# Attention and expert layer on one core: a reordered turn, a fourth small bank, six x halves, and squared norms refined on VectorE alone

**Trace summary.** The page is one execution under the profiler, slowest core; times in us unless marked ns, Lnnn a source line. Parts: engine busy times, 40 slices in busy tenths (PEclk is TensorE's granted clock), DMA queues, the critical chain, the costliest instruction groups (busy, mean ns, idle before and its releaser), DMA issues.

```text
span 1443.7 us, 38151 instructions
## 1 busy us (share of the span) xinstructions
PE 1250.0 (87%) x14334; PEld 994.5 (69%) x14334; DVE 819.6 (57%) x1910; ACT 662.9 (46%) x1140; POOL 763.1 (53%) x692
## 2 busy tenths in 40 slices
PE   4787777878787887754999999999999999999997
PEld 2555445455555554532878888888888888888886
DVE  6795867777786968682534444344444444344442
ACT  3776657677576766741323233332323333332322
POOL 3445445565455454673355555565555555565553
PEclk9888888888888878966999999999999999999999
DMA  4032333132323323325964444444444444344451
GB/s 156 28 107 89 118 88 119 30 129 76 107 75 89 118 75 118 119 72 171 279 167 73 80 75 73 71 75 78 75 75 76 79 75 78 68 78 74 78 78 15
DMA packets 156139, 133.73 MB, mean 93 GB/s; under 512 B 93825, under 2 KB 144258, under 8 KB 154946
## 3 DMA queue, kind: packets, MB, share of 16 engines
q1 hardware_dynamic: 122338, 95.58, 23.2%
q0 software_dynamic: 33632, 35.71, 15.6%
HBM read 61.83 MB, written 52.61 MB: 79 GB/s over the span
## 4 chain that ended last, share of the span: by engine, by line
PE 63%; DVE 16%; ACT 9%; DMA 5%; issue 4%; POOL 3%; SPq 0%; DVEq 0%; ACTq 0%; POOLq 0%
PE bank L948 26%; PE bank L964 25%; DMA area<-in_x_dram 3%; DVE area L1332 2%; DVE area L1218 2%; ACT area L512 2%; PE bank L825 2%; PE bank L732 2%; PE bank L811 2%; DVE area L1198 2%; PE bank L741 1%; ACT area L514 1%; ACT area L582 1%; ACT area L565 1%; ACT area L577 1%
## 5 line engine op out<-in xcount | busy, mean ns | idle before, releaser
L948 PE MATMUL bank<-area 128*128 128x256 f16 x3408 | 387.7, 274 | 18.7 <-DMA area<-xg 15.7
L964 PE MATMUL bank<-area 128*128 x3408 | 383.5, 273 | 0.0
L948 PEld LDWEIGHTS bank<-area 128*128 x3408 | 335.2, 98 | 60.1 <-issue 19.5
L1474 DVE TENSOR_SCALAR area<-area 128x512 f16<-128x512 f32 x284 | 128.5, 452 | 423.1 <-ACT area L639 414.3
L964 PEld LDWEIGHTS bank<-area 128*128 128x128 f16 x3408 | 333.3, 98 | 38.8
L1142 POOL DMA_INDIRECT out_dram<-area,mt x142 | 228.5, 1609 | 240.2 <-ACT area L649 213.7
L639 ACT ACTIVATE area<-bank 128x512 f32<-128x512 f32 x284 | 169.5, 597 | 190.0 <-PE bank L948 189.0
L649 ACT ACTIVATE area<-bank,mt 128x256 f32<-128x256 f32 x142 | 59.5, 470 | 329.5 <-PE bank L964 329.5
L1476 DVE SCALAR_TENSOR_TENSOR area<-area 128x512 f16<-128x512 f32 x284 | 196.7, 693 | 9.8
L1050 POOL DMA_INDIRECT slot_table<-area x128 | 136.7, 1068 | 121.3 <-DVE dump_f L1311 78.7
L1135 POOL DMA_INDIRECT xg<-xn_split,mt x142 | 143.5, 1010 | 44.7 <-issue 43.0
(11 more groups left out here) (178 smaller groups left out, 1499.1 us busy)
## 6 DMA issues: line engine op xcount, KB each, us to landing
area<-in_w_dram SPq DMA_DIRECT2D x32, 512.0 KB, 6.3
experts_split<-area SPq DMA_DIRECT2D x32, 512.0 KB, 4.3
area<-experts_split SPq DMA_DIRECT2D x8, 2048.0 KB, 8.0
area<-in_x_dram SPq DMA_DIRECT2D x16, 512.0 KB, 5.9
xn_split<-area SPq DMA_DIRECT2D x16, 512.0 KB, 3.0
out_dram<-area SPq DMA_DIRECT2D x32, 256.0 KB, 2.7
xg<-xn_split,mt POOLq DMA_INDIRECT x142, 2.9
area<-xg SPq DMA_TRANSPOSE x142
```

The lines of the kernel that those rows point to most:

```text
L948: mm = nc.tensor.matmul(big[j][:, i2 * TS:(i2 + 1) * TS], we[:, bass.ds(e * EXPERT + (k * 2048 + wl * 1024 + c * P), P)], moe_xT[t % XT][: ...
L964: mm = nc.tensor.matmul(yb[:, a * D:(a + 1) * D], hT[u % 2][:, c, hl, a * P:(a + 1) * P], we[:, bass.ds(e * EXPERT + off, D)], start=(c == ...
L1474: v.tensor_scalar(hT[u % 2][:, 2 * j:2 * j + 2, 0, :], h32[j], H_SCALE, None, ALU.mult).then_inc(mh_step, 1)
```

**Timings so far.**

| What | Value |
|---|---|
| median time | 1439.71 us |
| profiled execution: its own time / its span | 1445.27 us / 1443.7 us |
| TensorE busy | 1250.0 us (87%) |
| VectorE busy | 819.6 us (57%) |
| ScalarE busy | 662.9 us (46%) |
| GpSimd busy | 763.1 us (53%) |
| mean granted TensorE clock | 0.914 of full speed |
| of it, 200 to 270 us / 620 to 1443 us | 0.83 / 0.97 |
| VectorE busy, 200 to 270 us | 53.48 us of 70 |
| TensorE busy, 200 to 270 us | 52.88 us of 70 |

**Computes.**

```python
# x: [8, 1024, 256]; 16 heads of 16, 64 features; 8 experts, top 2, capacity int(1.25 * 8192 * 2 / 8) + 1
def _spherical_features(x, projection):
    x_norm = x / (jnp.linalg.norm(x, axis=-1, keepdims=True) + 1e-08)
    proj = jnp.einsum('bhsd,hfd->bhsf', x_norm, projection)
    return jax.nn.relu(proj) + YAT_EPS
...
Q, K, V = heads(x @ Wq + bq), heads(x @ Wk + bk), heads(x @ Wv + bv)
Qp, Kp = _spherical_features(Q, projection), _spherical_features(K, projection)
KV = jnp.einsum('bhsf,bhsd->bhfd', Kp, V)
QKV = jnp.einsum('bhsf,bhfd->bhsd', Qp, KV)
normalizer = jnp.einsum('bhsf,bhf->bhs', Qp, jnp.sum(Kp, axis=2))[..., None]
out = QKV / jnp.maximum(normalizer, 1e-06)       # then @ Wo + bo
...
probs = jax.nn.softmax(xf @ router_w.T, axis=-1)  # top 2, ranked per expert, kept below the capacity
h = jax.nn.silu(jnp.einsum('ech,ehf->ecf', buf, w1))
out_buf = jnp.einsum('ecf,efh->ech', h, w2)       # gathered back, weighted, + x
...
xn = _layernorm(x, axis=-1)
x = x + attention(xn, ...) + ffn(xn, ...)
```

**Modification.** The key features of token groups 0 and 1 of batch b + 1 move from the start of a turn to the end of the one before, on TensorE and ScalarE. The former key-value bank becomes a fourth small bank too: seven named uses take it one at a time, the other small uses keep a ring of three. There are six x halves, and both x loads of a turn are issued at its start; the normalised rows share memory with the squares. The refinement of the squared norms of half 1 moves from GpSimd to VectorE, in the ten operations that half 0 already used there (and one copy in, two for the guess). The low parts of the expert weights move from GpSimd to VectorE, and ScalarE no longer makes a separate scaling pass over those weights. Several smaller steps change their place in the queues.

```diff
-HALVES = 5
+HALVES = 6
+SIDE = ("kvT", "cn", "nrm0", "nrmT0", "out0", "nrm1", "nrmT1")
+RINGS = {side: [u for u in SEQ if (u[1] in SIDE) == side] for side in (False, True)}
-    return n % SMALL_BANKS, SEQ[n - SMALL_BANKS] if n >= SMALL_BANKS else None
+    return SMALL_BANKS if side else n % SMALL_BANKS, RINGS[side][n - depth] if n >= depth else None
-        small = [bank[0], bank[1], bank[6]]
+        small = [bank[0], bank[1], bank[6], bank[7]]
-        xn = view([HT, D], F32)
+        xn = sq.rearrange("p a b c -> p (a b c)").rearrange("p (h t d) -> p h t d", h=2, t=HT)
...
             if body and x_next:
                 x_load(sp, b + 2, 0)
+                x_load(sp, b + 2, 1)
...
-            nc.scalar.activation(w_raw[c % 2], w_raw[c % 2], ACT.Copy, scale=R_SCALE).then_inc(w_scaled, 1)
-            hold(act, w_scaled, e * 4 + c + 1)
-            nc.scalar.activation(w_st[c % 2][:, 0, :], w_raw[c % 2], ACT.Copy).then_inc(w_hi, 1)
+            nc.scalar.activation(w_st[c % 2][:, 0, :], w_raw[c % 2], ACT.Copy, scale=R_SCALE).then_inc(w_hi, 1)
...
         def pe_turn(pe, b, phase):
-            k_features(pe, b, 0)
             for g in range(1, NT // 2):
-                k_features(pe, b, g)
+                if g > 1:
+                    k_features(pe, b, g)
...
+            square_sums(pe, phase, b + 1, 1)
+            v_project(pe, phase, b + 1, HT)
+            v_project(pe, phase, b + 1, HT + 1)
+            square_turn(pe, phase, b + 1, 1)
+            k_features(pe, b + 1, 0)
+            o_project(pe, phase, b, 1)
+            v_project(pe, phase, b + 1, HT + 2)
+            v_project(pe, phase, b + 1, HT + 3)
+            k_features(pe, b + 1, 1)
...
-        def w_low(pool, e, c):
-            nc.gpsimd.tensor_tensor(w_st[c % 2][:, 1, :], w_raw[c % 2], w_st[c % 2][:, 0, :], ALU.subtract).then_inc(w_lo, 1)
+        def w_low(dve, e, c):
+            v.scalar_tensor_tensor(w_st[c % 2][:, 1, :], w_raw[c % 2], R_SCALE, w_st[c % 2][:, 0, :],
+                                   ALU.mult, ALU.subtract).then_inc(w_lo, 1)
-        def norm_refine(pool, b, half):
...
         def dve_turn(dve, b, phase, first=False):
             choose(dve, b)
-            v_over_norm(dve, b, 1, cha)
             if body:
                 normalise_rows(dve, b + 1, 0)
+                normalise_rows(dve, b + 1, 1)
...
+            w_low(dve, b, 0)
+            w_low(dve, b, 1)
+            if body:
                 norms(dve, phase, b + 1, 0)
-                v_over_norm(dve, b + 1, 0, chp)
             o_low(dve, b, 1)
             if body:
                 qk_halves(dve, b + 1, 1, 0, 4)
             out_drain(dve, phase, b, 0, first)
-            if body and b + 2 < B:
-                row_sums(dve, b + 2)
-                row_factors(dve, b + 2)
+            if body:
+                v_over_norm(dve, b + 1, 0, chp)
+                if b + 2 < B:
+                    row_sums(dve, b + 2)
+                norms(dve, phase, b + 1, 1)
+            w_low(dve, b, 2)
             out_drain(dve, phase, b, 1, first)
-            if body:
-                norms(dve, phase, b + 1, 1)
+            w_low(dve, b, 3)
+            if body:
+                if b + 2 < B:
+                    row_factors(dve, b + 2)
+                v_over_norm(dve, b + 1, 1, chp)
```

More of the change, by code:

```diff
@@ L61, in attn @@
     return [("attn", n) for n in names]
-BODY = (attn("rank", "vsum", "kvT") + prep("xT0", "xT1") + attn("cn", "ab0", "ab1", "ab2", "ab3") + prep("xT2", "xT3")
-        + attn("ab4", "ab5", "ab6", "ab7") + prep("v0", "v1", "nrm0", "v2", "nrmT0", "v3") + attn("oT0", "oT1", "out0", "out1")
-        + attn("oT2", "oT3") + prep("v4", "v5") + attn("out2", "out3") + prep("v6", "nrm1", "v7", "nrmT1"))
+BODY = (attn("vsum", "kvT") + prep("xT0", "xT1") + attn("rank", "cn", "ab0", "ab1", "ab2", "ab3")
+        + prep("xT2", "xT3") + attn("ab4", "ab5", "ab6", "ab7") + prep("v0", "v1", "nrm0", "v2", "v3", "nrmT0") + attn("oT0", "oT1")
+        + attn("out0", "out1", "oT2", "oT3") + prep("nrm1", "v4", "v5", "nrmT1") + attn("out2", "out3")
+        + prep("v6", "v7"))
 PREP = [u for u in BODY if u[0] == "prep"]
@@ L91 @@
        + [(u[0], u[1], B - 1) for u in TAIL])
-SLOT = {use: n for n, use in enumerate(SEQ)}
+RINGS = {side: [u for u in SEQ if (u[1] in SIDE) == side] for side in (False, True)}
+SLOT = {use: n for ring in RINGS.values() for n, use in enumerate(ring)}
 def small_use(use, b):
-    n = SLOT[(use[0], use[1], b)]
-    return n % SMALL_BANKS, SEQ[n - SMALL_BANKS] if n >= SMALL_BANKS else None
+    side = use[1] in SIDE
+    n, depth = SLOT[(use[0], use[1], b)], 1 if side else SMALL_BANKS
+    return SMALL_BANKS if side else n % SMALL_BANKS, RINGS[side][n - depth] if n >= depth else None
 class Chain:
@@ L230, in moe_attention @@
         vu = view([NT], F32)
-        grow = view([NT], F32)
-        shift = view([NT], F32)
+        grow = view([2, NT], F32)
+        shift = view([2, NT], F32)
         bo_two = view([2 * D], F16)
@@ L317, in moe_attention @@
         w_in = [sem(f"w_in{i}") for i in range(2)]
-        w_scaled, w_hi, w_lo = sem("w_scaled"), sem("w_hi"), sem("w_lo")
+        w_hi, w_lo = sem("w_hi"), sem("w_lo")
         w_out = [sem(f"w_out{i}") for i in range(2)]
@@ L409, in sp_turn @@
                 x_load(sp, b + 2, 0)
+                x_load(sp, b + 2, 1)
             if body:
                 xs_store(sp, b + 1, 0)
+                xs_store(sp, b + 1, 1)
             w_store(sp, b, 0)
             w_load(sp, b, 2)
-            if body:
-                xs_store(sp, b + 1, 1)
             w_store(sp, b, 1)
             w_load(sp, b, 3)
+            out_store(sp, b, 0)
+            out_store(sp, b, 1)
             w_store(sp, b, 2)
@@ L420, in sp_turn @@
                 w_load(sp, b + 1, 0)
[L421 to L426, removed]
             w_store(sp, b, 3)
@@ L429, in sp_turn @@
                 w_load(sp, b + 1, 1)
+            out_store(sp, b, 2)
+            out_store(sp, b, 3)
         def rows_turn(sp, t):
@@ L525, in k_relu, with q_relu @@
                                      big[j][:, :].rearrange("p (t m f) -> p t m f", t=2, m=KC), ACT.Relu).then_inc(feat_relu, 1)
-        def q_relu(act, b, half):
-            for p_ in range(PAIRS):
+        def q_relu(act, b, half, p0, p1):
+            for p_ in range(p0, p1):
                 n = 2 * NT + half * PAIRS + p_
@@ L543, in xn_high @@
             act.wait_ge(xn_ready, b * 2 + half + 1)
-            nc.scalar.copy(xhl[half][:, :, 0, :], xn).then_inc(xn_split, 1)
+            nc.scalar.copy(xhl[half][:, :, 0, :], xn[:, half]).then_inc(xn_split, 1)
         def xT_copy(act, phase, b, half):
@@ L564, in resid_rows @@
                 n = half * HT + t
-                ins = nc.scalar.activation(x_rows[:, t, :], x_rows[:, t, :], ACT.Identity, bias=shift[:, n:n + 1],
-                                           scale=grow[:, n:n + 1])
+                ins = nc.scalar.activation(x_rows[:, t, :], x_rows[:, t, :], ACT.Identity, bias=shift[:, b % 2, n:n + 1],
+                                           scale=grow[:, b % 2, n:n + 1])
             ins.then_inc(resid_ready, 1)
[L569 to L572, removed]
         def o_hi(act, b, half):
             act.wait_ge(o_ready, b * 2 + half + 1)
+            if half == 1:
+                act.wait_ge(attn_filled, nth("attn", "oT1", b))
             nc.scalar.copy(o_hl.rearrange("p t l (h d) -> p l t h d", h=H)[:, 0], nd[half][:, :, :, 0:HD]).then_inc(o_high, 1)
@@ L585, in act_turn @@
             body = phase == "body"
[L586 to L590, removed]
             k_relu(act, b, 2)
-            w_high(act, b, 1, first)
             k_relu(act, b, 3)
@@ L595, in act_turn @@
                 xn_high(act, b + 1, 0)
+            act.wait_ge(gate_in, b + 1)
+            nc.scalar.activation(eg, dl, ACT.Exp, scale=1.0 / R_SCALE).then_inc(gate_exp, 1)
+            act.wait_ge(vsum_ready, b + 1)
+            q_relu(act, b, 0, 0, 4)
             nc.scalar.copy(cs_b.rearrange("p h d -> p (h d)"), take(act, phase, "attn", "vsum", b)[:, 0:H * (HD + 1)]) \
                 .then_inc(attn_taken, 1)
-            q_relu(act, b, 0)
+            if body:
+                xn_high(act, b + 1, 1)
+            q_relu(act, b, 0, 4, PAIRS)
             if body:
@@ L602, in act_turn @@
                 .then_inc(attn_taken, 1)
[L603 to L607, removed]
             act.wait_ge(attn_filled, nth("attn", f"ab{HT - 1}", b))
-            q_relu(act, b, 1)
+            q_relu(act, b, 1, 0, PAIRS)
             if body:
                 xT_copy(act, phase, b + 1, 1)
+            w_high(act, b, 0, first)
+            w_high(act, b, 1, first)
+            if body:
                 qk_read_half(act, b + 1, 0, 0, 2)
@@ L620, in act_turn @@
                 v_copy(act, phase, b + 1, 3)
+            o_hi(act, b, 1)
             oT_copy(act, phase, b, 0)
-            o_hi(act, b, 1)
             if body:
@@ L625, in act_turn @@
```

(142 more changed lines are left out.)

24 lines of the change are left out of this document (8 added, 16 removed).

**Estimate beforehand.** No engine is full in the first 640 us or so; a chain of waits sets the 79.3 us turn. Sum: 1439.7 - 58 (six turns) - 2.5 (the seventh) + 3 (last batch) = 1382 us, range 1358 to 1412 us.

**After the run.** Faster: a run takes 2.6% less time than it did.

The changed kernel took 1403.49 us (median of 4 runs, 1399.45 to 1405.16), beside 1440.58 us for the kernel before; the ratio is 0.9735, with an interval of 0.9702 to 0.9769. That is 37 us less, faster as forecast and inside the range, but 21 us above the 1382 us that the sum gave. The two profiled executions (spans 1443.7 and 1397.8 us) lie 45.9 us apart, more than the medians do, since the one before (1445.27 us) was longer than the four timed ones and the one after (1399.45 us) is the shortest of its four.

The account below looks back on a forecast made before the run.

Parts of the forecast that it names:

- The x load: VectorE's wait for the second x half: with six halves, about 7.2 us back in each of six turns.
- The refinement of the norms: Norm refinement of half 1, moved from GpSimd to VectorE: 2.9 us there, so 4.5 us a turn come back.
- shorter normalising: Row normalising on VectorE, averaging 813 ns beside a running GpSimd: without GpSimd's residues, about 3 us a turn back.
- The weight residues: VectorE takes over four weight residues of some 1.2 us each: a cost of 5 us a turn, counted in full.
- The last batch: Last batch: may lose 3 us, because its last weight residues now sit between the output drains.
- The way to a slower time: Single fourth bank lines up norms, transpose, drain behind VectorE's queue: 1 us a turn net stall, about 1448 us; slower 0.07.

**Why the prediction was right in direction and range, and wrong in its terms.**

The main cause of the measured 37 us (1440.6 to 1403.5 us): the changed order removes 14.2 us of VectorE idle time from a turn of 79.5 us and adds 6.5 us of VectorE work, which leaves 71.9 us. The forecast was 69.5 us. The largest part that pays by itself is the sixth x half: put alone into the kernel before, it gave 23 us (1420.9 us, ratio 0.984); taken out of the changed kernel, it cost 31 us (1434.3 us). To the rest the weight residues on VectorE and the key features a turn ahead contribute, and the refinement's move takes 18 us away; the fourth small bank and the smaller moves in the queues were not tried by themselves. Taken out one at a time the parts come to 31 + 17 + 36 - 18 = 66 us by the medians (29 + 14 + 33 - 20 = 56 us by the ratios to the kernel before, which ran beside each), not 37, so they depend on each other, and shares of the 37 us can't be given.

**The x load.** The prediction took a 7.2 us wait for six turns, 43 us. Right mechanism, oversized term: alone it gave 23 us. The six waits were 40 us in all, 6.7 us a turn: the turn that was read had one of the longer ones. And without them the turn fell by 4.0 us only, from 79.5 to 75.5 us, because VectorE then waited 1.5 us a turn for the output product and its own work grew by 0.8 us. The length of a wait on the chain is the most that its removal can give; what ends next has to be read as well.

**The refinement of the norms.** This step failed, in sign. The prediction compared 7.7 us (371.7 to 379.4 us) for the refinement with GpSimd and 2.9 us on VectorE, and booked 4.5 us a turn in favour of the move, where its own numbers give 4.8. With the refinement put back on GpSimd, and all else as changed, the kernel took 1385.3 us, 18 us less. On VectorE it stands ahead of a weight residue and the output drain that frees the bank for TensorE's v projections, so its 3.9 us (with the copy and the guess) are on the chain. On GpSimd it runs while VectorE does that work, and VectorE waits only 1.7 us a turn for its end, where it waited 4.1 us in the old order. Most of the wait that the prediction read had been made by the old order. The 18 us hold also what that run changed beside it: a later start of GpSimd's adds, and a granted clock of 0.92 in place of 0.88 in the two turns.

**VectorE and GpSimd side by side.** The prediction expected 3 us a turn from shorter normalising, because the residues leave GpSimd. The size came: 812 to 408 ns for a row tile, 3.2 us a turn. The reason did not: with the residues back on GpSimd a row tile still took 407 ns, so it is the new place of the normalising in the queue that freed it. And the delay moved. The row factors' first operation, 8 elements a partition, went from 172 to 2340 ns, and it runs from 419.46 to 421.79 us while GpSimd's add runs from 419.22 to 421.76 us. The Trainium skill, in the section "Who interferes with whom" of "SBUF — State Buffer", says that the two engines share a port pair as an exclusive lock, and that the second to issue blocks fully while the first holds it; this trace agrees, with 2340 ns. With those adds left out VectorE's work was 3.5 us a turn shorter, yet the time, 1396.9 us (1390.4 to 1407.0), is not clearly below 1403.5 us: in the profiled execution of 1407 us VectorE waited 3.4 us a turn for the key-value sum instead. A second delay stands where it can cost time: the cast of the key-value tile went from 576 to 1957 ns beside another GpSimd subtraction, and it is on the chain that ended last, 1.4 us a turn. No run takes it away.

**The weight residues.** The prediction booked them as a pure cost of 5 us a turn. Their duration was right (four of 1217 ns), the sign of the term was not: with them back on GpSimd VectorE was busy 68.9 in place of 65.6 us a turn, and the kernel took 1439.2 us. One multiplication of the refinement a turn took 4.99 us in place of 0.29, until two of GpSimd's subtractions beside it were done. The same section of the Trainium skill says that a VectorE instruction with two SBUF inputs contends with a GpSimd instruction that reads SBUF; this multiplication has two SBUF inputs, and agrees. That the first to issue has the lock does not show here: by the trace the multiplication began 0.6 us before the first of those subtractions. Of the 36 us some 15 arose in the last batch, where the residues stood ahead of GpSimd's gathers (81.8 us in place of 67.2 from the first maximum to the first gathered rows). Another part may come from ScalarE's four passes more; no run separates that.

**The key features.** The prediction gave their move no term of its own. Put back at the start of their turn they cost 17 us (1420.6 us): VectorE waits 3.2 us a turn for the key-value sum.

**The last batch.** The prediction allowed 3 us of loss. From its first maximum on VectorE to the first gathered rows on the DMA queue it took 71.6 us before (602.04 to 673.68) and 67.2 after (563.58 to 630.75), so the batch as a whole lost nothing.

**The way to a slower time.** The prediction's strongest one was that the single fourth bank strings norms, key-value transpose and output drain into one line. The slower time did not come, and VectorE's idle time fell to 6.2 us a turn. What the single bank costs, no run shows.

So the total came out within the range partly by luck: two wrong signs, the refinement and the residues, pulled in opposite directions. What stays open: how the 37 us divide between the parts, since the runs take parts out of the new order and only one puts a part into the old; and whether the refinement on GpSimd would still pay together with other places for the residues.

**What to carry to other kernels.**

Read a wait on the chain as an upper bound, and ask what ends next: here 6.7 us of waiting a turn were worth 4.0 us. When a change reorders queues, price each engine's step at its new place: slow work on a side engine can be nearly free if its result is needed late (here 1.7 us of waiting for some 8 us of GpSimd work), and fast work on the main engine can cost its full length if another engine's release stands behind it. An operation that moves from GpSimd to VectorE has two prices, its own duration and what it did to VectorE's other operations while it ran next door; compare busy time per turn before and after, not the operation's duration alone.

**What the runs showed of the hardware that was not expected.**

A VectorE operation on 8 elements a partition can take as long as the GpSimd operation beside it: 2340 ns in place of 172. It concerns also a cast of 272 elements a partition (576 to 1957 ns) and a multiplication with both inputs in SBUF, which lay still across two GpSimd subtractions (0.29 to 4.99 us), so that taking 4.8 us of work off VectorE and giving it to GpSimd made VectorE's busy time 3.3 us a turn longer.
